# Redistributing the hand-over from the last graph convolution to the token FFN: last residual on GpSimd, all early gathers in the earlier stage, coarser selection steps on TensorE

**Profile.** How to read it: one execution, slowest core, us unless ns; L and a number is a source line. 1 busy time by engine, 2 the same in 40 slices (tenths; PEclk the granted TensorE clock), 3 DMA queues, 4 the chain that set the end, 5 groups by cost and what they waited for, 6 DMA issues and landing times. The chain is left out here.

```text
span 1783.6 us, 35614 instructions
## 1 busy us (share of the span) xinstructions
PE 1595.0 (89%) x11957; PEld 1403.6 (79%) x11957; DVE 1069.1 (60%) x1879; ACT 1093.6 (61%) x2002; POOL 81.4 (5%) x116
## 2 busy tenths in 40 slices
PE   5776777699999999998999799999999999997696
PEld 5666666599999999996666699987789998775455
DVE  5598889589999999996455311214241122677661
ACT  2387777688888888884334465565665555555221
POOL 3000000000000000002000100000000000021223
PEclk9888888699999999998999899999999999999798
DMA  7325555255030212203000244345554434564211
GB/s 205 90 70 158 158 175 150 81 157 122 16 97 22 71 40 60 52 1 87 1 0 0 58 124 122 106 123 135 131 138 123 123 105 123 140 178 125 62 46 37
DMA packets 134300, 170.03 MB, mean 95 GB/s; under 512 B 17104, under 2 KB 125829, under 8 KB 134178
## 3 DMA queue, kind: packets, MB, share of 16 engines
q1 hardware_dynamic: 124268, 155.61, 32.3%
q0 software_dynamic: 6368, 9.36, 2.1%
q10 hardware_dynamic: 3542, 3.46, 0.8%
HBM read 114.58 MB, written 53.76 MB: 94 GB/s over the span
## 5 line engine op out<-in xcount | busy, mean ns | idle before, releaser
L1611 PE MATMUL ps_sets<-arena,kinds_mem 125*125 125x195 bf16 (+1 forms) x2500 | 447.0, 247 | 24.8 <-DVE kinds_mem L1370 16.7
L1354 ACT ACTIVATE kinds_mem<-ed_rows,es_mask 125x625 bf16<-125x625 f32 x500 | 366.9, 810 | 59.2 <-PE ps_sets L1617 31.1
L1617 PE MATMUL ps_sets<-arena,kinds_mem 125*125 125x195 bf16 (+1 forms) x2300 | 396.7, 248 | 0.0
L1611 PEld LDWEIGHTS ps_sets<-arena,kinds_mem 125*125 125x125 bf16 x2500 | 342.4, 137 | 31.7 <-DVE kinds_mem L1370 23.6
L2779 ACT ACTIVATE onewide<-ring 125x625 fp32r (+1 forms) x350 | 239.7, 721 | 180.4 <-PE oneps L2508 106.7
L1617 PEld LDWEIGHTS ps_sets<-arena,kinds_mem 125*125 125x125 bf16 x2300 | 308.1, 134 | 0.0
L2480 PE MATMUL oneps<-onewide,parts_a 125*128 125x376 f32 (+1 forms) x2000 | 294.3, 309 | 9.0 <-DVEq L2567 7.6
L2480 PEld LDWEIGHTS oneps<-onewide,parts_a 125*128 125x128 f32 x2000 | 292.3, 190 | 10.1 <-DVEq L2565 7.9
L2508 PE MATMUL oneps<-oneparts_b,onewide 125*125 125x512 f32 x1125 | 263.7, 395 | 0.0
L2508 PEld LDWEIGHTS oneps<-oneparts_b,onewide 125*125 125x125 f32 x1125 | 207.6, 185 | 54.6 <-DVE onefull L2639 2.1
L1362 DVE TENSOR_TENSOR kinds_mem<-kinds_mem,blk 125x2500 bf16<-125x2500 bf16 x120 | 182.4, 1520 | 33.6 <-ACT kinds_mem L1354 28.5
(11 more groups left out here) (452 smaller groups left out, 1837.6 us busy)
## 6 DMA issues: line engine op xcount, KB each, us to landing
ring<-counts SPq DMA_DIRECT2D x50, 683.6 KB
ring<-countsT SPq DMA_DIRECT2D x45, 683.6 KB
countsT<-kinds_mem SPq DMA_DIRECT2D x25, 683.6 KB
blk<-counts SPq DMA_DIRECT2D x20, 546.9 KB
counts<-blk SPq DMA_DIRECT2D x3, 3418.0 KB
counts<-kinds_mem SPq DMA_DIRECT2D x2, 3418.0 KB
ed_rows<-ed_dram SPq DMA_DIRECT2D x16, 273.4 KB
ring<-counts SPq DMA_DIRECT2D x50, 79.3 KB
```

What stands on the lines that cost most here:

```text
L1354: return k.nc.scalar.activation(kinds_of(k)[:, slot, 0, :], k.ed_b[:, h, :], ACT.Relu, scale=MASK_SCALE, bias=k.es_mask[:, t, h:h + 1])
L1611: t_.matmul(out[0], kind[0], z[0], start=(t == 0), stop=False)
L1617: last = t_.matmul(out[1], kind[1], z[1], start=False, stop=(t == T - 1))
```

**Starting point.**

| | before |
|---|---|
| median of 3 runs | 1786.6 us |
| the profiled execution's own time | 1785.31 us |
| its span | 1783.6 us |
| mean granted TensorE clock | 0.954 |
| PE busy | 1595.0 us (89%) |
| DVE / ACT / POOL busy | 1069.1 / 1093.6 / 81.4 us |
| FFN stage, first instruction to end of span | 1663.43 to 1783.6 us |
| mean of a GpSimd TENSOR_SCALAR, 20x256 f32 (L1768) | 914 ns |
| mean of a GpSimd TENSOR_TENSOR, 20x256 f32 (L1770) | 717 ns |
| ScalarE's load of the Sqrt table, and of GELU again, in the first `hidden` (from 1676.39 and 1678.08 us) | 1.28 us each |
| TensorE's weight loads for the transposes of group 2 begin | 1726.57 us |

**Computes.**

```python
def _L1_gnn_ref(x, edge_index, W1, b1, W2, b2, a):
    ...
    h = _prelu(_hconv(x, W1, b1, src, dst, n), a)
    h = _hconv(h, W2, b2, src, dst, n) + x
    return _prelu(h, a)

def _L1_ffn_ref(x, attention_mask, wr, br, w1, b1, w2, b2):
    weights = (jnp.einsum('bsd,do->bso', x, wr) + br)[..., 0]
    k = max(1, int(CAPACITY * s))
    kk = k - 1 if k > 1 else 1
    _, idx = jax.lax.top_k(weights, k)
    sel_idx = idx[:, :kk]
    sel = jnp.take_along_axis(x, sel_idx[:, :, None], axis=1)
    h = jax.nn.gelu(jnp.einsum('bkd,dh->bkh', sel, w1) + b1)
    y = jnp.einsum('bkh,hd->bkd', h, w2) + b2
    w_sel = jnp.take_along_axis(weights, sel_idx, axis=1)
    y = y * w_sel[..., None]
    processed = jnp.zeros_like(x).at[batch_idx, sel_idx].set(y)
    return processed + x
...
    x = x + _L1_gnn_ref(_layernorm(x, axis=-1), edge_index, ...)
    x = x + _L1_ffn_ref(_layernorm(x, axis=-1)[None], ...)[0]
```

**Modification.** The residual rows of the last block (layer norm and bias) are computed by GpSimd after the last count tile was widened, in memory of the ring, and no longer by VectorE ahead of the sums of the block before. All seven early gathers are issued in the convolution stage; before, three were there and four at the start of the FFN stage. In the FFN stage the Sqrt for the last block moves from the middle of the first `hidden` to its end, TensorE waits for the transposed rows of group 1 before `results(0)` instead of inside it, and the counts, masks and ids of the second search stand at other places in TensorE's order: the ids, for one, after the second tile of `results(1)` instead of after the first. Two intermediate results of VectorE go to other memory.

```diff
@@ convolutions_phase: memory and semaphores
-        raw = k.num_mem[:, 0:U * F].rearrange("p (u f) -> p u f", u=U)
-        resid_last = raw
+        resid_last = k.resid_mem
...
@@ convolutions_phase, GpSimd
                 pool.wait_ge(wide_done, TB * (Q_LAST + len(LAST)) + RB * U)
+                for u in range(U):
+                    t = (U - 1) * U + u
+                    g.tensor_scalar(resid_last[:, u, :], X[:, t, :], k.MV[:, t, 0:1], rstd[:, t:t + 1], ALU.subtract, ALU.mult)
+                g.drain()
+                g.tensor_tensor(out=resid_last[:, :, :], in0=resid_last[:, :, :], in1=bias[:, 1, :].unsqueeze(1).to_broadcast([P, U, F]), op=ALU.add)
+                g.drain().then_inc(resid_done, 1)
                 pool.wait_ge(x_stored, 48 * (U - 1))
                 pool.wait_ge(s1.ids_done, 1)
-                for c in range(3):
+                for c in range(NTS):
                     g.indirect_dma_start(out=k.early_rows[:, c, :], out_offset=None, in_=k.x_dram[0:SURE_T * P, :],
-                                         in_offset=bass.IndirectOffsetOnAxis(ap=k.early_ids[:, c:c + 1], axis=0)).then_inc(k.early_in, 16)
+                                         in_offset=bass.IndirectOffsetOnAxis(ap=k.early_ids[:, c:c + 1], axis=0)).then_inc(k.early_in[0 if c < 3 else 1], 16)
@@ convolutions_phase, VectorE
-                        first = tmp if n == 3 else raw
-                        v.scalar_tensor_tensor(out=first[:, kk, :], in0=lo, scalar=share, in1=rows, op0=ALU.mult, op1=ALU.add)
+                        v.scalar_tensor_tensor(out=raw[:, kk, :], in0=lo, scalar=share, in1=rows, op0=ALU.mult, op1=ALU.add)
...
-                    row_weights(dve, root_done, i + 1, v, k, std, i, full)
+                    row_weights(dve, root_done, i + 1, v, k, std, i, raw)
...
                     if i == U - 2:
-                        residual(U - 1)
                         weights(i - 1)
                         rest(i - 1)
...
                 choice_places(dve, v, k, s1, k.early_pos, k.early_ids)
+                dve.wait_ge(resid_done, 1)
                 for some in LAST:
                     means_out(3, U - 1, some)
@@ ffn_phase, GpSimd
                 clear_past(k, pool)
-                for c in range(GROUP[1][0], NTS):
-                    g_.indirect_dma_start(out=rows(c), out_offset=None, in_=k.x_dram[0:SURE_T * P, :],
-                                          in_offset=bass.IndirectOffsetOnAxis(ap=row_ids(c), axis=0)).then_inc(rows_in[1], 16)
                 pool.wait_ge(s.ids_done, 1)
@@ ffn_phase, ScalarE
                     for o in range(HB8):
                         m = HB8 * g + o
-                        if g == 0 and o == 4:
-                            last_root()
...
                 copies(0)
                 for g in range(NGR):
                     hidden(g)
+                    if g == 0:
+                        act.wait_ge(x_done, 1)
+                        a.activation(std[:, last], k.MV[:, last, 1], ACT.Sqrt, bias=k.eps[:, 0:1])
+                        a.drain().then_inc(std_done, 1)
                     if g + 1 < NGR:
                         copies(g + 1)
@@ ffn_phase, TensorE
-                                if u == tiles[-1] and o == HB8 - 1:
-                                    done.then_inc(o_done, 1)
-                                if HB8 * u + o in after:
-                                    after[HB8 * u + o]()
+                            if u == tiles[-1]:
+                                done.then_inc(o_done, 1)
+                            if u in after:
+                                after[u]()
...
-                def first_count():
-
-                    pe.wait_ge(ht_ready, sum(BANKN[0:EARLY_GROUPS]))
-                    choice_counts(pe, t_, k, s, 0)
...
                 pe.wait_ge(w_in, 16)
-                results(0, {1: first_count, 7: count(1), 13: count(2), 19: count(3), 23: count(4)})
-                hidden(1, {1: count(5), 3: count(6), 4: count(7), 6: lambda: choice_masks(pe, t_, k, s)})
-                results(1, {HB8 - 1: lambda: choice_ids(pe, t_, s)})
+                pe.wait_ge(ht_ready, sum(BANKN[0:EARLY_GROUPS]))
+                results(0, {0: count(0), 1: count(1), 2: count(2)})
+                hidden(1, {0: count(3), 2: count(4), 3: count(5), 5: count(6), 6: count(7), 7: lambda: choice_masks(pe, t_, k, s)})
+                results(1, {1: lambda: choice_ids(pe, t_, s)})
@@ program
-        k.hots_mem = k.ring_mem[:, 2 * NTS * XR:RB * U * QB]
-        k.early_in = sem("early_in")
+        k.resid_mem = k.ring_mem[:, 2 * NTS * XR:2 * (NTS * XR + U * F)].bitcast(FP32).rearrange("p (u f) -> p u f", f=F)
+        k.hots_mem = k.ring_mem[:, 2 * (NTS * XR + U * F):RB * U * QB]
+        k.early_in = [sem(f"early_in{g}") for g in range(2)]
```

More of the change, by code:

```diff
@@ L2344, in convolutions_phase @@
         full = sb(name + "full", [P, U, F], FP32)
+        raw = k.num_mem[:, 0:U * F].rearrange("p (u f) -> p u f", u=U)
         std = sb(name + "std", [P, T], FP32)
         resid = k.last_rows
-        raw = k.num_mem[:, 0:U * F].rearrange("p (u f) -> p u f", u=U)
-        resid_last = raw
+        resid_last = k.resid_mem
         s1 = Choice(sb, sem, name + "c_", SURE_T, SURE, NTS, k.hots_mem)
@@ L2374, in convolutions_phase @@
                                                      sem(name + "rest_stored"))
-        weights_done, x_stored = sem(name + "weights_done"), sem(name + "x_stored")
+        weights_done, x_stored, resid_done = sem(name + "weights_done"), sem(name + "x_stored"), sem(name + "resid_done")
         with nc.Block() as block:
@@ L2635, in means_out @@
                         rows = bias[:, 0, :] if n < 3 else resid_last[:, kk, :] if end else resid[:, kk, :]
-                        first = tmp if n == 3 else raw
-                        v.scalar_tensor_tensor(out=first[:, kk, :], in0=lo, scalar=share, in1=rows, op0=ALU.mult, op1=ALU.add)
+                        v.scalar_tensor_tensor(out=raw[:, kk, :], in0=lo, scalar=share, in1=rows, op0=ALU.mult, op1=ALU.add)
                         v.drain()
-                        v.scalar_tensor_tensor(out=(k.last_rows if end else full)[:, kk, :], in0=hi, scalar=share, in1=first[:, kk, :],
+                        v.scalar_tensor_tensor(out=(k.last_rows if end else full)[:, kk, :], in0=hi, scalar=share, in1=raw[:, kk, :],
                                                op0=ALU.mult, op1=ALU.add).then_inc(c_out, 1)
@@ L2659, in residual @@
                 def residual(i):
-                    out = resid_last if i == U - 1 else resid
-                    layernorm(out, i)
-                    v.tensor_tensor(out=out[:, :, :], in0=out[:, :, :], in1=bias[:, 1, :].unsqueeze(1).to_broadcast([P, U, F]), op=ALU.add)
+                    layernorm(resid, i)
+                    v.tensor_tensor(out=resid[:, :, :], in0=resid[:, :, :], in1=bias[:, 1, :].unsqueeze(1).to_broadcast([P, U, F]), op=ALU.add)
                     v.drain()
@@ L2860, in ffn_phase @@
         x_stored, w_in, b_in = sem("f_x_stored"), sem("f_w_in"), sem("f_b_in")
-        rows_in = [k.early_in, *(sem(f"f_rows_in{g}") for g in range(1, NGR))]
+        rows_in = [*k.early_in, sem("f_rows_in2"), sem("f_rows_in3")]
         rest_done, rest_stored = sem("f_rest_done"), sem("f_rest_stored")
@@ L2994, in copies @@
                         done.then_inc(ht_ready, 1)
[L2996 to L2999, removed]
                 def hidden(g):
```

**After the run.** Run time went up by 0.66%.

The changed kernel takes 1798.24 us (median, 1796.96 to 1799.32) against 1786.42 us before, a ratio of 1.0066 (95% interval 1.0049 to 1.0085): 11.8 us slower.

What follows compares the result with a forecast made beforehand. TensorE was taken as the limit in the last 180 us, except where it waits for VectorE, the change of stage or gathered rows: 1786.6 - 2.3 + 6.1 + 4.0 = 1794.4 us, range 1790.5 to 1798.0 us.

Steps and rivals of the forecast that it cites:

- Four more gathers add 6.1 us: Before the FFN stage: four more GpSimd gathers at 1.21 + 0.30 us each delay the change of stage by 6.1 us.
- The residual's move gains 2.3 us: Before the last block's sums: VectorE loses 3.3 us of residual work, so about 2.3 us of TensorE's wait goes.
- The Sqrt behind the first hidden step gives back what its uninterrupted run saves: Early FFN stage: the uninterrupted step saves TensorE 2 us; Sqrt with its 1.28 us table load delays results(0)'s copies, cancelling that.
- The ids come 4.9 us later, of which coarser places for the counts cost 1 us: FFN stage, second search: ids come one tile of results (3.6 us) later, coarser count places cost about 1 us; 4.9 us in all.
- the half microsecond that was to spare: FFN stage: before the change, group 2's gathered rows were normalised at 1726.15 us, half a microsecond ahead of their use.
- TensorE waits for the gathered rows, and this part ends 4.0 us later: FFN stage, group 2: with later ids TensorE now waits for the gathered rows, so this part ends 4.0 us later.
- the 3.6 us that the forecast's scaling from a narrow one gave: GpSimd's residual, some 8 us in all: its sum was estimated as five times a narrow operation's 0.7 us.

**Why the prediction had the direction but not the size.**

**The main cause.** The kernel became 11.8 us slower (1786.4 to 1798.2 us) for two reasons of about the same weight. Four indirect gathers now stand ahead of a change of stage that waits for GpSimd: with the residual on VectorE in both, the stretch from the start of the last convolution pass to the FFN stage is 156.45 us with three gathers there and 162.78 us with seven, +6.3 us. And the new order of TensorE and ScalarE in the FFN stage costs 6.0 us: with that stage's order put back alone, the stage took 121.34 us instead of 127.31 us, and the kernel 1790.8 us. Half of the 6.0 us is TensorE at 1.2 GHz, behind a wait that the new order makes.

The parts add up:

| part | shown by | us |
|---|---|---|
| four gathers more ahead of the stage | 162.78 - 156.45 | +6.3 |
| residual moved to GpSimd | 161.01 - 162.78 | -1.8 |
| FFN stage in the old order: half clock lasts longer in its first hidden step | 121.34 - 120.16 | +1.2 |
| FFN stage, new order | 127.31 - 121.34 | +6.0 |
| sum | | +11.7 |

The first two repeat well: without the four gathers but with the residual on GpSimd the stretch is 154.69 us, which gives -6.3 us and -1.8 us again. The last two are read from single executions, and the clock makes them vary: with the new order the FFN stage took 127.31, 126.4, 125.5 and 123.3 us in four kernels. The medians support the 6.0 us: each set against the kernel before that was measured with it, the changed kernel is 11.8 us slower and the one with the FFN order put back 5.9 us.

**"Four more gathers add 6.1 us": right.** GpSimd issues one in 1.51 us (1.21 + 0.30), and the stage starts 3.2 to 4.2 us after the last. The measured price is 6.3 us. That VectorE no longer waits 3.8 us for the rows of group 1 brought nothing, as forecast: with that wait back, TensorE began `results(0)` at the same distance from the start of the stage.

**"The residual's move gains 2.3 us": about the right net, by luck.** The net gain is 1.8 us, but two things larger than its error weren't forecast, and they cancel. TensorE gained more than the wait: its last pass over the counts became 2.6 us shorter and began 1.5 us sooner, as the granted clock no longer fell to about 0.5 behind the wait. But GpSimd's 2.88 us bias addition held up one of VectorE's 0.20 us additions for 2.92 us, in the middle of the search on which the gathers depend. With the bias addition left out, all five additions took 0.20 us each and the stretch was 2.7 us shorter (158.29 us). The forecast asked only whether GpSimd would be done in time, which it was, and not whom it would block meanwhile. The Trainium skill, SBUF — State Buffer, section "SBUF: two separate sides", says that a VectorE operation with two SBUF inputs and a GpSimd operation that reads SBUF share a port pair under an exclusive lock, so that the loser waits for the whole instruction. For the bias addition this trace agrees, with 2919 ns for an instruction whose median is 201 ns. For the five scaled copies that GpSimd ran just before, also out of SBUF and 1.23 us each, it doesn't: VectorE's two-input operations beside them took at most 0.11 us longer than before.

**"The Sqrt behind the first hidden step gives back what its uninterrupted run saves": right in kind.** TensorE waits 2.77 us ahead of `results(0)` for the copies that stand behind the Sqrt and its 1.28 us table load. Counted from the start of the stage, `results(0)` begins 21.95 us in, against 20.10 us before and 21.32 us with the FFN order put back. So the new order costs 0.6 us here; the other 1.2 us are the longer half clock of that first hidden step, for which the forecast had no term. What sets its length stays open: it is not the idle time ahead of it alone, as 12.7 us of idle time were followed by a longer half-clock stretch than 19.1 us in another run.

**"The ids come 4.9 us later, of which coarser places for the counts cost 1 us": the total nearly right, by luck.** They came 5.4 us later. From `results(0)` to the ids it is 3.5 us more, which is the one tile of results alone; the coarser places cost nothing. The 1.9 us by which `results(0)` itself came later took their place. Nor do the forecast's own figures add up: 4.9 us less the half microsecond that was to spare is 4.4 us, not 4.0 us.

**"TensorE waits for the gathered rows, and this part ends 4.0 us later": this is the step that failed, by its size.** The wait was 2.15 us, and TensorE began group 2 4.2 us later, close to the forecast. But the forecast priced the wait by its length alone. Behind it the granted clock fell to 0.50 (1.2 GHz) until 1746 us, with TensorE fully busy, and the hidden step of group 2 took 13.35 us instead of 10.35 us: 3.0 us more. So the FFN stage became 7.1 us longer and not 4.0 us, and 3.0 us of the 3.1 us between are the half clock. The rest of the miss, 0.8 us, lies ahead of the stage, in the gathers and the residual. When the wait was filled with matmuls that nobody needs, the same step took 10.35 us with at least as much memory traffic beside it, so the cause is the wait and not the transfers. In the four kernels without a wait there the step took 10.35 us each time, in the four with one 10.35 us once and 11.78 to 13.35 us three times. The Trainium skill, TensorE: Matmul & The Clock Gate, section "HAM oscillation — how this bites in real kernels", describes the same course in a kernel whose waits for DMA let the clock fall, so that the next block of matmuls starts cold; here the granted clock of 0.50 shows it.

With TensorE's order put back but the Sqrt left late, the FFN stage became only 3.3 us shorter, not 6.0 us: VectorE got the Sqrt's result late, TensorE waited 2.87 us for the first count's input, and the clock fell at that place (24 matmuls in 7.35 us instead of 5.66 us). The two parts of the new order are not independent: the loss moves to whichever wait is left.

**What to carry to other kernels.**

Price a new wait of TensorE by its length and by the half-clock stretch that may follow (2.15 us and 3.0 us here), and read the granted clock behind the waits that the trace of before already has: one stood there, and taking it away was worth more than its length. Work that is moved to GpSimd has to be off the critical path and must also not hold up VectorE instructions that are on it; here a 2.88 us addition did, and 1.23 us copies hardly. Gathers issued by GpSimd ahead of a change of stage cost their issue time in full (6.3 us for four here), even when nobody needs their data yet.

**What the runs showed of the hardware that was not expected.**

- The granted clock fell behind waits of TensorE of 2.15 us (changed kernel; also 2.15 us with the residual back on VectorE) and 2.87 us. A wait of 1.57 us in one run left it at 1.00, one of 1.49 us with a shorter one behind it let it fall. The hidden step of group 2 took 10.35, 11.78, 12.90 or 13.35 us accordingly. Why near-equal waits differ stays open; it may be part of the spread of 1.5 to 7.4 us between executions of one kernel, which isn't shown.
- A GpSimd addition of 125x1280 fp32 took 2.88 us, less than the 3.6 us that the forecast's scaling from a narrow one gave; a scaled copy of 125x256 took 1.23 us (6.14 us for five), more than the 0.91 us of a narrow one.
- With the residual on GpSimd, 3.2 to 3.5 us passed from its last gather to the next stage, with it on VectorE 3.9 and 4.2 us. The cause stays open; it is some 0.6 us of the 1.8 us net gain.
